# Two local attention blocks: the last tile's roots on VectorE, a new order for tiles 2 and 3, and one copy moved from ScalarE to VectorE

## The chip, the cores and the metric

The kernel runs on the 8 cores of one Trainium2 chip, each with its own share of the batch and the same program. The metric is the device time of the slowest core, in microseconds (us); lower is better.

## What is computed

The reference runs four parts one after the other, each with a layer norm and a residual around it: a 16-head attention, two layers of local attention with a gated feed-forward, a delta-rule mixer, and a quantised feed-forward. The change touches only the two local layers. Each core has 512 tokens of width 128 there. Cut to what matters, one layer is:

```python
h = shift_token(x)
q, k, v = split(h @ wqkv)                 # 8 heads of 64
q = l2norm(q) * qs                        # t / |t|, per head and token
k = l2norm(k) * ksc
q, k = rotary_xpos(q, k)
# local_attention, windows of 64 tokens and the window before:
sim = einsum('bhwid,bhwjd->bhwij', bq, bk)
sim = where(mask, -max, sim)
attn = softmax(sim, axis=-1)
out = einsum('bhwij,bhwjd->bhwid', attn, bv)
x = x + out @ wo
# then a layer norm and a gated feed-forward on x
```

## The kernel before

`local_block` holds one local layer. Its 512 tokens are NT = 4 tiles of 128 tokens, t = 0 to 3. Every engine runs a list of steps written out by hand, one order for each engine, and steps of different engines are tied by counting semaphores. An instruction that waits holds everything behind it on its engine. The block ends with a join of all engines, and the second layer is the same code once more.

The steps of a tile t, with their engine:

- `project(t)` (TensorE): q and k of the tile into two PSUM banks. `square(t)` (ScalarE), `rotate(t)`, `rotate_swapped(t)`, `sum_squares(t)` (VectorE): the products with the rotary tables, and the squared norms in `sums`.
- `add_swap(t)` (GpSimd, line 1159): adds the two rotary products, 1024 elements a partition. It waits for `rotate_swapped(t)` alone.
- `roots`: turns `sums` into inverse square roots, 16 numbers a partition. First comes line 791, a maximum with a small number as TENSOR_SCALAR; behind it come the steps. For tiles 0 to 2 it is VectorE's, with the eight instructions of `rsqrt_steps` (lines 104 to 111). For tile 3 it is GpSimd's, between its `add_swap(3)` and `scale(3)`, with the twelve of `rsqrt_plain_steps` and line 791 before them.
- `scale(t)` (GpSimd, line 1166): k times its root. It waits for the roots and for `add_swap(t)`.
- `turn_qk(t)` (TensorE, line 841): eight transposes. `copy_qk(t)` (ScalarE): two copies of 512 elements. `score(t)` (TensorE, line 873): masks and scores, into banks 4 and 5 for even t and 0 and 1 for odd t.
- `maxima(t)` (VectorE, lines 1234 and 1235): the largest score of each head and its product with the root. `exponential(t)` (ScalarE, line 1079): eight instructions. `denominators(t)` (VectorE, lines 1243 and 1245): sums and reciprocals.
- `turn_probs(t)` (TensorE, line 887): eight transposes of the probabilities, back into the tile's score banks. `copy_probs(t)`: copies them to `pT`, 1024 elements. Tile 1's is VectorE's (line 1216), tiles 0 and 2 are ScalarE's (line 1095), and so is tile 3's, in two halves.
- `weigh(t)` (TensorE, line 909): probabilities times v into bank AV, which is one for all tiles. `scale_out(t)` (VectorE, line 1253) empties it, and `weigh(t)` waits for `scale_out(t - 1)`.
- `turn_out(t)`, `copy_out(t)` (VectorE, line 1221), `project_out(t)` (TensorE, line 929), `residual(t)` (VectorE, line 1259): the output projection. `project_out(0)` writes bank 5, one of tile 2's score banks, and so waits until tile 2's probabilities are copied.

`score(3)` writes the banks of tile 1's probabilities and waits for `copy_probs(1)`. The orders around the change are in the diff below.

Of the kernel before, what the change touches and what calls it, by code (L numbers as in the profile page):

```python
# [6 lines left out]
ALU = mybir.AluOpType  # L7
# [5 lines left out]
I32 = mybir.dt.int32  # L13
# [4 lines left out]
NT = S // P  # L18
# [48 lines left out]
def link(eng, count, ins):  # L67

    up(count, ins)
    eng.wait_ge(count.sem, count.n)  # L70
# [30 lines left out]
def rsqrt_steps(dve, c, v, y, t, done=None, gain=1.0):  # L101
# [11 lines left out]
        last.then_inc(done, 1)  # L113
    else:
        link(dve, c, last)


def rsqrt_plain_steps(pool, c, v, y, t, done):

    link(pool, c, pool.tensor_scalar(y.bitcast(I32), v.bitcast(I32), -0.5, float(MAGIC), ALU.mult, ALU.add))  # L120
    for first, (scale, shift) in ((True, (1.0, -10.0 / 3.0)), (False, (-0.5, 1.5))):
        link(pool, c, pool.tensor_tensor(t[0], y, y, ALU.mult))
        link(pool, c, pool.tensor_tensor(t[0], t[0], v, ALU.mult))
        link(pool, c, pool.tensor_scalar(t[1], t[0], scale, shift, ALU.mult, ALU.add))
        if first:
            link(pool, c, pool.tensor_tensor(t[1], t[1], t[0], ALU.mult))
            link(pool, c, pool.tensor_scalar(t[1], t[1], 0.375, 5.0 * 0.375, ALU.mult, ALU.add))
            link(pool, c, pool.tensor_tensor(y, y, t[1], ALU.mult))
    pool.tensor_tensor(y, y, t[1], ALU.mult).then_inc(done, 1)


def rsqrt_power(pool, m, ready, done, v, y):
# [589 lines left out]
def local_block(m, ctx, phase, l):  # L722
# [27 lines left out]
        "h_done down_ready y_done next_ready x_done set_pool set_dve tables z_done bias_done "  # L750
        "exp_half turned_half copied_half p_copied_1 f_measured f_rooted "
        "late_copied")
    chain, pool_chain = Count(phase.one("dve")), Count(phase.one("pool"))
    w, x, y = m.layer[l], m.x, m.y
    h_in, h_f, h_scaled, r_row = (sb(n, [P, S]) for n in ("h_in", "h_f", "h_scaled", "r_row"))
    rot, swap, sq = sb("rot", [P, NT, 2, INNER]), sb("swap", [P, 2, 2, INNER]), sb("sq", [P, 2, 2, INNER])
# [16 lines left out]
    SC = lambda t: 4 if t % 2 == 0 else 0  # L773
    scores = lambda t: ps[:, SC(t):SC(t) + 2, :].rearrange("p a (c k) -> p (a c) k", c=4)
    heads = lambda a: a.rearrange("p j (h d) -> p j h d", h=H1)
    POOL_ROOTS = 3


    WARM_IN, WARM_DOWN, WARM_NEXT = 1, 8 if last_layer else 2, (4, 6)
# [14 lines left out]
    with nc.Block() as block:  # L794
# [12 lines left out]
        def _(pe):  # L807
# [82 lines left out]
            def weigh(t):  # L890
                if t == 0:
                    pe.wait_ge(s.past_loaded, 16 * (2 * NT - 1))
                    pe.wait_ge(s.product, 3 * NT + 3)
                    pe.wait_ge(s.squared, NT)
                else:
                    pe.wait_ge(s.o_scaled, t)
                if t == NT - 1:
                    pe.wait_ge(s.copied_half, 1)
                elif t == 1:
                    pe.wait_ge(s.p_copied_1, 1)  # L900
                else:
                    pe.wait_ge(s.p_copied, t // 2 + 1)
                for a in range(2):
                    if a and t == NT - 1:
                        pe.wait_ge(s.p_copied, NT - 1)
                    for c in range(4):
                        head = slice((2 * c + a) * HD1, (2 * c + a + 1) * HD1)
                        for half, values in enumerate((past, v)):
                            last = pe.matmul(ps[64 * half:64 * half + 64, AV, head],
                                             pT[:, t % 2, a, c, 64 * half:64 * half + 64], values[:, t, head],  # L910
                                             start=True, stop=True)
                last.then_inc(s.weighed, 1)
# [9 lines left out]
            def project_out(t):  # L922
                pe.wait_ge(s.o_copied, t + 1)
                if t == 0:
                    pe.wait_ge(s.p_copied, 2)
                elif t == 2:
                    pe.wait_ge(s.res_done, 1)
                for c in range(4):
                    last = pe.matmul(ps[:, RES[t], 0:P], oT[:, c, tile(t)], w.wo[:, c, :], start=c == 0, stop=c == 3)
                last.then_inc(s.res_ready, 1)  # L930
# [67 lines left out]
            weigh(0)  # L998
            score(2)
            turn_probs(1)  # L1000
            turn_out(0)
            turn_qk(3)
            turn_probs(2)
            score(3)
            weigh(1)
            project_out(0)
            weigh(2)
            turn_out(1)
# [34 lines left out]
        def _(act):  # L1043
# [89 lines left out]
            copy_probs(0)  # L1133
            copy_qk(2)
            exponential(1)
            exponential(2)
            copy_qk(3)
            copy_probs(2)
            exponential(3)
            copy_probs(3)  # L1140
            if first:
# [13 lines left out]
        @block.gpsimd  # L1155
        def _(pool):
            def add_swap(t):
                pool.wait_ge(s.product, 3 * (t + 2))
                pool.tensor_tensor(rot[:, t, :, :], rot[:, t, :, :], swap[:, t % 2, :, :],  # L1159
                                   ALU.add).then_inc(s.added, 1)  # L1160

            def scale(t):
                pool.wait_ge(s.roots, t + 1)
                pool.wait_ge(s.added, t + 1)
                part = rot[:, t, 1, :].rearrange("p (h d) -> p h d", d=HD1)
                pool.tensor_tensor(part, part, root[:, t, H1:].unsqueeze(2).to_broadcast([P, H1, HD1]),  # L1166
                                   ALU.mult).then_inc(s.scaled, 1)

            pool.memset(past[0:64, 0, :], 0.0).then_inc(s.set_pool, 1)
            pool.memset(kT[:, :, 0:WIN], 0.0).then_inc(s.set_pool, 1)  # L1170
            pool.memset(scratch[:], 0.0).then_inc(s.set_pool, 1)
            if first:
                norm.invert_half(m, pool, 1, 1)
            for t in range(NT):
                add_swap(t)
                if t >= POOL_ROOTS:
                    roots(pool, pool_chain, rsqrt_plain_steps, (root_t[:, 2, :], root_t[:, 3, :]), t)
                scale(t)
            for t in range(NT):

                pool.wait_ge(s.res_done, t + 1)
                pool.tensor_tensor(y_plus[:, t, :], y[:, t, :], w.b2_row[:], ALU.add).then_inc(s.bias_done, 1)
                if t % 2:
                    pair = slice(t - 1, t + 1)
                    pool.wait_ge(s.f_measured, t // 2 + 1)
                    pool.tensor_tensor(f_root[:, pair], f_var[:, pair], m.minus_half[:].to_broadcast([P, 2]),
                                       ALU.pow).then_inc(s.f_rooted, 1)
            if last_layer:
                for h in range(2):
                    norm.invert_half(m, pool, h, h + 1)  # L1190
                norm_next.invert_half(m, pool, 0, 1)

        @block.vector
        def _(dve):
# [18 lines left out]

            def copy_probs(t):
                dve.wait_ge(s.p_turned, t + 1)
                dve.tensor_copy(pT[:, t % 2, :, :, :].rearrange("p a c k -> p (a c k)"),
                                ps[:, SC(t):SC(t) + 2, :].rearrange("p a c -> p (a c)")).then_inc(s.p_copied_1, 1)

# [131 lines left out]
            maxima(1)  # L1350
            rotate_swapped(3)
            sum_squares(3)
            denominators(0)
            maxima(2)
            scale_out(0)
            copy_probs(1)
            copy_out(0)
            denominators(1)
            denominators(2)
            maxima(3)  # L1360
            scale_out(1)
            residual(0)
            scale_out(2)
            copy_out(1)
# [992 lines left out]
```

## Time and profile before

| | us |
|---|---|
| median of 2 runs | 302.01 (301.55 to 302.48) |
| the profiled execution, its own time | 300.85 |
| its span on the slowest core, core 6 | 299.1 |
| spans of the 8 cores | 296.6 to 299.1 |

The profile records one execution. Its span runs from the first to the last instruction of a core; the execution's own time has some more around it. Over the whole span of core 6 TensorE's matmuls are busy 84%, VectorE 69%, ScalarE 48% and GpSimd 35%. The local blocks begin at 94.0 and 153.3 us, and the delta block behind them at 214.7 us. A timeline row gives the start, the duration, the engine, the line, the operation, what it writes and reads, and how many instructions are merged in it. A row by windows gives, for a stretch, its length and then the busy time and the count of instructions of each engine, TensorE's granted clock as a share of full speed, and the DMA's share.

### The profile page before, as it was taken

How to read it: one execution, taken by the hardware profiler on the slowest of the kernel's cores; microseconds unless marked ns; L12 is line 12 of the kernel's file. 1: busy time of each engine (PE TensorE's matmuls, PEld its weight loads, DVE VectorE, ACT ScalarE, POOL GpSimd, SP SyncE). 2: the span in 40 equal slices, each digit the busy share in tenths (PEclk: the TensorE clock that was granted, in tenths of full speed). 3: DMA queues.
4: the chain of work that ended last, by engine and by line, in shares of the span. 5: the costliest groups of instructions: out<-in, count | busy, mean ns of one | idle time of the engine just before them, and what ended most of it. 6: DMA issues, size and time to landing. Idle time of an engine off the chain costs nothing. (4 is left out here: it accounts for less than half of the span.)

```text
span 299.1 us, 7297 instructions; the slowest of 8 cores (296.6 to 299.1 us)
## 1 busy us (share of the span) xinstructions
PE 250.4 (84%) x2846; PEld 193.6 (65%) x2846; DVE 207.1 (69%) x550; ACT 142.7 (48%) x297; POOL 103.8 (35%) x160
## 2 busy tenths in 40 slices
PE   4999999999986975699988776999697967769892
PEld 4667666677653444478763565888685966658782
DVE  5488676762138999948759999778779885325835
ACT  2779666666521647755526468734237213002030
POOL 6911546667013355700314555020341240001301
PEclk9999999999999999989999979999996567555887
DMA  4568458000000220000003100000000000000001
GB/s 116 166 164 284 115 145 261 2 0 3 2 0 1 66 57 2 3 1 2 0 2 92 32 3 0 4 0 2 2 0 2 2 1 4 4 5 2 0 0 35
DMA packets 11154, 11.85 MB, mean 40 GB/s; under 512 B 4976, under 2 KB 7920, under 8 KB 11120
## 3 DMA queue, kind: packets, MB, share of 16 engines
q1 hardware_dynamic: 10832, 11.13, 13.5%
q8 instruction: 22, 0.36, 0.5%
q10 hardware_dynamic: 288, 0.26, 0.3%
q14 instruction: 12, 0.10, 0.1%
HBM read 8.77 MB, written 0.26 MB: 30 GB/s over the span
## 5 line engine op out<-in xcount | busy, mean ns | idle before, releaser
L635 DVE TENSOR_REDUCE a_negm<-ps 128x2 f32<-128x1024 f32 x32 | 38.0, 1220 | 14.0 <-PE ps L338 13.8
L521 ACT ACTIVATE a_prob<-ps 128x512 f32<-128x512 f32 x64 | 34.1, 605 | 9.2 <-PE ps L360 9.2
L204 PE MATMUL ps<-ident 128*128 128x128 f32 x146 | 22.2, 308 | 7.8 <-DMA ident<-in_ident 4.0
L360 PE MATMUL ps<-a_qx,a_kz 128*128 128x256 f32 x128 | 25.5, 305 | 1.9 <-ACT a_prob L521 1.4
L204 PEld LDWEIGHTS ps<-ident 128*128 128x128 f32 x146 | 20.9, 222 | 9.1 <-DMA ident<-in_ident 4.0
L1079 ACT ACTIVATE b_prob<-ps,b_low_scaled,b_root 128x128 f32<-128x128 f32 x64 | 23.2, 477 | 5.5 <-DVE b_low_scaled L1235 5.5
L360 PEld LDWEIGHTS ps<-a_qx,a_kz 128*128 128x128 f32 x128 | 19.8, 189 | 7.0 <-ACT a_prob L521 4.0
L1159 POOL TENSOR_TENSOR b_rot<-b_rot,b_swap 128x1024 f32<-128x1024 f32 x8 | 18.9, 2366 | 14.7 <-DVE b_swap L1211 14.7
L338 PE MATMUL ps<-a_kz,a_qg 128*128 128x512 f32 x64 | 22.1, 427 | 0.5 <-DVE a_kz L665 0.4
L366 PE MATMUL ps<-a_prob,a_va 128*32 128x256 f32 x256 | 17.9, 385 | 0.0
L814 PE MATMUL ps<-b_wqkv,b_h_in 128*128 128x512 f32 x32 | 15.5, 605 | 1.6 <-DVE b_h_in L1324 1.0
L1557 PE MATMUL ps<-c_w_taps,c_xp 128*128 128x256 f32 (+1 forms) x64 | 15.0, 407 | 1.4 <-ACT c_xp L1844 1.4
L841 PE MATMUL ps<-ident,b_rot 128*128 128x128 f32 x64 | 9.8, 303 | 6.4 <-POOL b_rot L1166 6.3
L841 PEld LDWEIGHTS ps<-ident,b_rot 128*128 128x128 f32 x64 | 7.8, 154 | 10.8 <-POOL b_rot L1166 10.8
L1557 PEld LDWEIGHTS ps<-c_w_taps,c_xp 128*128 128x128 f32 x64 | 13.0, 261 | 2.6 <-ACT c_xp L1844 1.6
L338 PEld LDWEIGHTS ps<-a_kz,a_qg 128*128 128x128 f32 x64 | 9.7, 188 | 7.1 <-issue 4.5
L887 PE MATMUL ps<-ident,b_prob 128*128 128x128 f32 x56 | 9.5, 320 | 5.0 <-ACT b_prob L1079 5.0
L1234 DVE TENSOR_REDUCE b_low<-ps 128x8 f32<-128x1024 f32 x8 | 9.8, 1221 | 4.5 <-PE ps L873 4.5
L1166 POOL TENSOR_TENSOR b_rot<-b_rot,b_root 128x512 f32<-128x512 f32 x8 | 8.3, 1042 | 12.0 <-DVE b_root L111 11.8
L887 PEld LDWEIGHTS ps<-ident,b_prob 128*128 128x128 f32 x56 | 7.6, 165 | 6.2 <-ACT b_prob L1079 6.2
L1200 DVE TENSOR_TENSOR b_rot<-ps,b_direct 128x1024 f32<-128x1024 f32 (+1 forms) x10 | 10.1, 1007 | 2.0 <-PE ps L814 1.7
L604 POOL CAST a_m_pad<-a_negm 128x8 bf16<-128x8 f32 x8 | 1.7, 218 | 27.3 <-DVE a_negm L635 27.3
(359 smaller groups left out, 630.3 us busy)
## 6 DMA issues: line engine op xcount, KB each, us to landing
b_past<-b_v SPq DMA_DIRECT2D x14, 128.0 KB, 2.4
b_wqkv<-in_b_wqkv SPq DMA_DIRECT2D x2, 768.0 KB, 9.2
c_w_taps<-in_c_taps SPq DMA_DIRECT2D x1, 768.0 KB, 4.6
b_w<-in_b_w SPq DMA_DIRECT2D x2, 341.0 KB, 9.0
b_wo<-in_b_wo SPq DMA_DIRECT2D x2, 256.0 KB, 8.9
b_direct<-in_b_direct SPq DMA_DIRECT2D x2, 256.0 KB, 4.8
b_swap<-in_b_swap SPq DMA_DIRECT2D x2, 256.0 KB, 5.1
a_kz<-a_kg SPq DMA_DIRECT2D x8, 64.0 KB, 2.0
```

Source lines behind the costliest of these rows:

```text
L204: pe.matmul(m.ps[:, bank, at:at + P], m.ident[:], m.ident[:], start=True, stop=True)
L338: pe.matmul(out, qg[:, g, tile(qt)], kz[:, g, j + i, :], start=True, stop=True).then_inc(s.scored, 1)
L360: last = pe.matmul(ps[:, EX + k % 3, half(i)], kz[:, g, j, tile(2 * pair + i)], qx[:, v, :], start=True, stop=True)
L366: return pe.matmul(ps[rows(j, QUAD), OUT, 0:HALF], va[:, kt, GH * (v // 2) + j, :], prob[:, q % 3, j, half(i)], start=kt == 0, stop=kt == ...
L521: act.activation(prob[:, q % 3, j, :], ps[:, EX + exp_item(e) % 3, :], ACT.Exp).then_inc(s.act_served, 1)
L635: dve.tensor_reduce(negm[:, g, qt, j:j + 2], ps[:, bank:bank + 2, :], AX.X, ALU.max, negate=True).then_inc(s.dve_served, 1)
L814: last = pe.matmul(ps[:, bank + i, :], h_in[:, tile(t)], w.wqkv[:, i * INNER:(i + 1) * INNER], start=True, stop=True)
L841: last = pe.transpose(ps[:, bank, tile(c)], rot[:, t, j, tile(c)], m.ident[:])
L887: last = pe.transpose(ps[:, SC(t) + a, tile(c)], prob[:, t % 2, a, c, :], m.ident[:])
L1079: last = act.activation(prob[:, t % 2, a, c, :], scores(t)[:, at, :], ACT.Exp, bias=low_scaled[:, t % 2, at:at + 1], scale=root[:, t, head ...
L1159: pool.tensor_tensor(rot[:, t, :, :], rot[:, t, :, :], swap[:, t % 2, :, :], ALU.add).then_inc(s.added, 1)
L1557: last = pe.matmul(to, xp[:, at:at + P], w.taps[:, k, columns], start=k == 0, stop=k == TAPS - 1)
```

## The change

`roots` of tile 3 moves from GpSimd to VectorE, behind `sum_squares(3)`, in the form that the other tiles use; `rsqrt_plain_steps` goes. On TensorE `turn_qk(3)` and `score(3)` come ahead of `turn_out(0)` and `turn_probs(2)`. On ScalarE `copy_qk(3)` comes ahead of `exponential(2)`. `copy_probs(2)` moves from ScalarE to VectorE, and `copy_probs(1)` there ahead of `scale_out(0)`; `maxima(3)` comes ahead of `denominators(2)` and `copy_out(0)`. The waits follow: `p_copied_1` now counts VectorE's copies of tiles 1 and 2, `p_copied` ScalarE's of tiles 0 and 3.

```diff
--- before.py
+++ after.py
@@ -113,20 +113,6 @@
         last.then_inc(done, 1)
     else:
         link(dve, c, last)
-
-
-def rsqrt_plain_steps(pool, c, v, y, t, done):
-
-    link(pool, c, pool.tensor_scalar(y.bitcast(I32), v.bitcast(I32), -0.5, float(MAGIC), ALU.mult, ALU.add))
-    for first, (scale, shift) in ((True, (1.0, -10.0 / 3.0)), (False, (-0.5, 1.5))):
-        link(pool, c, pool.tensor_tensor(t[0], y, y, ALU.mult))
-        link(pool, c, pool.tensor_tensor(t[0], t[0], v, ALU.mult))
-        link(pool, c, pool.tensor_scalar(t[1], t[0], scale, shift, ALU.mult, ALU.add))
-        if first:
-            link(pool, c, pool.tensor_tensor(t[1], t[1], t[0], ALU.mult))
-            link(pool, c, pool.tensor_scalar(t[1], t[1], 0.375, 5.0 * 0.375, ALU.mult, ALU.add))
-            link(pool, c, pool.tensor_tensor(y, y, t[1], ALU.mult))
-    pool.tensor_tensor(y, y, t[1], ALU.mult).then_inc(done, 1)
 
 
 def rsqrt_power(pool, m, ready, done, v, y):
@@ -750,7 +736,7 @@
         "h_done down_ready y_done next_ready x_done set_pool set_dve tables z_done bias_done "
         "exp_half turned_half copied_half p_copied_1 f_measured f_rooted "
         "late_copied")
-    chain, pool_chain = Count(phase.one("dve")), Count(phase.one("pool"))
+    chain = Count(phase.one("dve"))
     w, x, y = m.layer[l], m.x, m.y
     h_in, h_f, h_scaled, r_row = (sb(n, [P, S]) for n in ("h_in", "h_f", "h_scaled", "r_row"))
     rot, swap, sq = sb("rot", [P, NT, 2, INNER]), sb("swap", [P, 2, 2, INNER]), sb("sq", [P, 2, 2, INNER])
@@ -773,7 +759,6 @@
     SC = lambda t: 4 if t % 2 == 0 else 0
     scores = lambda t: ps[:, SC(t):SC(t) + 2, :].rearrange("p a (c k) -> p (a c) k", c=4)
     heads = lambda a: a.rearrange("p j (h d) -> p j h d", h=H1)
-    POOL_ROOTS = 3
 
 
     WARM_IN, WARM_DOWN, WARM_NEXT = 1, 8 if last_layer else 2, (4, 6)
@@ -896,13 +881,13 @@
                     pe.wait_ge(s.o_scaled, t)
                 if t == NT - 1:
                     pe.wait_ge(s.copied_half, 1)
-                elif t == 1:
-                    pe.wait_ge(s.p_copied_1, 1)
+                elif t:
+                    pe.wait_ge(s.p_copied_1, t)
                 else:
-                    pe.wait_ge(s.p_copied, t // 2 + 1)
+                    pe.wait_ge(s.p_copied, 1)
                 for a in range(2):
                     if a and t == NT - 1:
-                        pe.wait_ge(s.p_copied, NT - 1)
+                        pe.wait_ge(s.p_copied, 2)
                     for c in range(4):
                         head = slice((2 * c + a) * HD1, (2 * c + a + 1) * HD1)
                         for half, values in enumerate((past, v)):
@@ -922,7 +907,7 @@
             def project_out(t):
                 pe.wait_ge(s.o_copied, t + 1)
                 if t == 0:
-                    pe.wait_ge(s.p_copied, 2)
+                    pe.wait_ge(s.p_copied_1, 2)
                 elif t == 2:
                     pe.wait_ge(s.res_done, 1)
                 for c in range(4):
@@ -998,11 +983,11 @@
             weigh(0)
             score(2)
             turn_probs(1)
-            turn_out(0)
             turn_qk(3)
-            turn_probs(2)
             score(3)
             weigh(1)
+            turn_out(0)
+            turn_probs(2)
             project_out(0)
             weigh(2)
             turn_out(1)
@@ -1133,9 +1118,8 @@
             copy_probs(0)
             copy_qk(2)
             exponential(1)
+            copy_qk(3)
             exponential(2)
-            copy_qk(3)
-            copy_probs(2)
             exponential(3)
             copy_probs(3)
             if first:
@@ -1173,8 +1157,6 @@
                 norm.invert_half(m, pool, 1, 1)
             for t in range(NT):
                 add_swap(t)
-                if t >= POOL_ROOTS:
-                    roots(pool, pool_chain, rsqrt_plain_steps, (root_t[:, 2, :], root_t[:, 3, :]), t)
                 scale(t)
             for t in range(NT):
 
@@ -1213,6 +1195,8 @@
 
             def copy_probs(t):
                 dve.wait_ge(s.p_turned, t + 1)
+                if t >= 2:
+                    dve.wait_ge(s.weighed, t - 1)
                 dve.tensor_copy(pT[:, t % 2, :, :, :].rearrange("p a c k -> p (a c k)"),
                                 ps[:, SC(t):SC(t) + 2, :].rearrange("p a c -> p (a c)")).then_inc(s.p_copied_1, 1)
 
@@ -1350,15 +1334,17 @@
             maxima(1)
             rotate_swapped(3)
             sum_squares(3)
+            roots(dve, chain, rsqrt_steps, root_t[:, 1, :], 3)
             denominators(0)
             maxima(2)
+            copy_probs(1)
             scale_out(0)
-            copy_probs(1)
+            denominators(1)
+            maxima(3)
             copy_out(0)
-            denominators(1)
+            scale_out(1)
+            copy_probs(2)
             denominators(2)
-            maxima(3)
-            scale_out(1)
             residual(0)
             scale_out(2)
             copy_out(1)
```

## Rows read from the trace of the kernel before

**Rows 1.** The page's head: the span of the slowest core.

```profile
span 299.1 us, 7297 instructions; the slowest of 8 cores (296.6 to 299.1 us)
```

**Rows 2.** The spans of all cores, with the mean granted clock of TensorE; core 7.

```profile
core 7: 298.9 us, clock 0.900
```

**Rows 3.** Timeline, VectorE, second block, core 6; [idle before <- what ended it].

```profile
177.74 1.21 DVE L1226 TENSOR_REDUCE b_sums<-b_sq 128x16 f32<-128x1024 f32 x1
178.86 1.21 DVE L1243 TENSOR_REDUCE b_den<-b_prob 128x8 f32<-128x1024 f32 x1
180.11 0.20 DVE L1245 RECIPROCAL b_rden<-b_den 128x8 f32<-128x8 f32 x1
180.77 1.23 DVE L1234 TENSOR_REDUCE b_low<-ps 128x8 f32<-128x1024 f32 x1 [0.46 <-PE ps L873]
...
182.11 0.69 DVE L1253 TENSOR_TENSOR b_o<-ps,b_rden 128x512 f32<-128x512 f32 x1
182.82 1.22 DVE L1216 COPY b_pT<-ps 128x1024 f32<-128x1024 f32 x1
...
188.49 1.23 DVE L1234 TENSOR_REDUCE b_low<-ps 128x8 f32<-128x1024 f32 x1 [0.93 <-PE ps L873]
...
189.84 0.69 DVE L1253 TENSOR_TENSOR b_o<-ps,b_rden 128x512 f32<-128x512 f32 x1
...
191.84 0.69 DVE L1253 TENSOR_TENSOR b_o<-ps,b_rden 128x512 f32<-128x512 f32 x1 [0.97 <-PE ps L909]
```

**Rows 4.** Timeline, VectorE, second block: roots of tile 0, then of tile 2.

```profile
161.42 0.16 DVE L791 TENSOR_SCALAR b_sums<-b_sums 128x16 f32<-128x16 f32 x1
...
173.31 0.30 DVE L791 TENSOR_SCALAR b_sums<-b_sums 128x16 f32<-128x16 f32 x1
173.65 0.17 DVE L104 TENSOR_SCALAR b_root<-b_sums 128x16 int32<-128x16 int32 x1
...
175.20 1.22 DVE L1234 TENSOR_REDUCE b_low<-ps 128x8 f32<-128x1024 f32 x1
```

**Rows 5.** Timeline, GpSimd, second block.

```profile
158.62 2.36 POOL L1159 TENSOR_TENSOR b_rot<-b_rot,b_swap 128x1024 f32<-128x1024 f32 x1 [4.55 <-DVE b_swap L1211]
...
171.21 2.37 POOL L1159 TENSOR_TENSOR b_rot<-b_rot,b_swap 128x1024 f32<-128x1024 f32 x1 [1.49 <-DVE b_swap L1211]
175.36 1.04 POOL L1166 TENSOR_TENSOR b_rot<-b_rot,b_root 128x512 f32<-128x512 f32 x1 [1.78 <-DVE b_root L111]
177.90 2.37 POOL L1159 TENSOR_TENSOR b_rot<-b_rot,b_swap 128x1024 f32<-128x1024 f32 x1 [1.50 <-DVE b_swap L1211]
```

**Rows 6.** Timeline, TensorE, second block.

```profile
181.69 1.09 PE L887 MATMUL ps<-ident,b_prob 128*128 128x128 f32 x8 [1.04 <-ACT b_prob L1079]
...
187.26 1.10 PE L873 MATMUL ps<-b_kT,b_qT 64*64 64x128 f32 x32
...
189.38 1.16 PE L929 MATMUL ps<-b_wo,b_oT 128*128 128x128 f32 x8
190.58 0.27 PE L909 MATMUL ps<-b_past,b_pT 128*64 128x64 f32 x1
```

**Rows 7.** Timeline, ScalarE, second block: exponential(2), eight instructions.

```profile
182.23 2.90 ACT L1079 ACTIVATE b_prob<-ps,b_low_scaled,b_root 128x128 f32<-128x128 f32 x8 [0.60 <-DVE b_low_scaled L1235]
```

**Rows 8.** First block: VectorE on core 7, on core 6; busy by windows, core 6.

```profile
118.73 1.21 DVE L1226 TENSOR_REDUCE b_sums<-b_sq 128x16 f32<-128x1024 f32 x1
...
133.21 0.69 DVE L1253 TENSOR_TENSOR b_o<-ps,b_rden 128x512 f32<-128x512 f32 x1 [1.12 <-issue]
...
118.81 1.21 DVE L1226 TENSOR_REDUCE b_sums<-b_sq 128x16 f32<-128x1024 f32 x1
...
134.87 0.69 DVE L1253 TENSOR_TENSOR b_o<-ps,b_rden 128x512 f32<-128x512 f32 x1 [1.12 <-issue]
...
122.90:126.60 3.70, 1.47 (x12) 0.99 (x10) 3.67 (x6) 2.90 (x8) 2.55 (x8) 1.00 0.01 2
126.60:130.00 3.40, 3.40 (x20) 2.64 (x22) 1.57 (x3) 1.73 (x3) 0.00 (x0) 0.51 0.00 0
```

## The prediction

> **What bounds the kernel now.** I read the page's head first for the span that a prediction has to be added to [rows 1], then the spans of the cores: the time is that of the slowest, and another core is within 0.2 us of it [rows 2]. The change touches one stage, which runs twice, once in each local block: from the sum of squares of tile 3 to the weighing of tile 2. I call the start of that sum zero and give all times below as offsets from it. VectorE's timeline of the second block comes next [rows 3], since the stage runs there at full clock, then the same engine's roots [rows 4], GpSimd's timeline [rows 5], TensorE's [rows 6] and ScalarE's [rows 7], and last the first block on the cores 6 and 7 side by side [rows 8].
>
> What is to be seen: VectorE is busy almost throughout. It stands idle only ahead of maxima(2) (0.46 us) and maxima(3) (0.93 us), both for TensorE's scores, and then for weigh(2), which ends in scale_out(2) at 191.84, offset 14.10 [rows 3]. weigh(2) starts at 190.58, offset 12.84, as soon as scale_out(1) has emptied its bank [rows 3, 6]. scale_out(1) stands in VectorE's queue behind maxima(3), which waits for score(3). So the path is: roots of tile 3 on GpSimd, scale(3), turn_qk(3), its copies, the turn of tile 2, score(3), maxima(3), scale_out(1), weigh(2), scale_out(2). Behind scale_out(2) both engines run a fixed order that the change leaves alone, so the start of scale_out(2) is the mark by which I price it. In the first block it stands at 14.48 on core 7 (133.21 less 118.73) and at 16.06 on core 6 (134.87 less 118.81), whose granted clock was 0.51 for 3.4 us of the stage [rows 8].
>
> **What the change does to VectorE.** It adds nine small instructions for the roots of tile 3, and one copy of 1024 elements, copy_probs(2). It takes nothing off VectorE. Without any stall the roots cost 1.75 us: 0.16 for the first, 0.04 to the second (from 173.61, where the first ends for tile 2, to 173.65), and 1.55 for the other eight (173.65 to 175.20) [rows 4].
>
> The stall is the choice that carries this prediction. The first of the nine (line 791, a TENSOR_SCALAR) takes 0.16 us for tile 0 and 0.30 us for tile 2 [rows 4]. For tile 0 GpSimd's addition of swapped halves had ended before it (158.62 plus 2.36 is 160.98, against 161.42). For tile 2 GpSimd was still in it, from 171.21 for 2.37 us, to 173.58, and line 791 ended at 173.61 [rows 4, 5]. So the instruction seems held until GpSimd's ends. For tile 3 it would be issued at offset 1.12 (where denominators(0) now starts, 178.86 less 177.74), while GpSimd's addition runs from 0.16 to 2.53 (177.90 plus 2.37) [rows 3, 5]. Held, it ends at 2.56 and not at about 1.3. The two readings are: held to the end, roots over at 2.59 plus 1.55, or 4.15; or merely 0.13 us longer beside GpSimd, over at about 3.0. I take the first, because the end of the instruction follows GpSimd's by 0.03 us, and all four cases in the trace (tiles 1 and 2 of both blocks) look alike. The Trainium skill's "SBUF — State Buffer", section "Who interferes with whom", speaks against the change in the same way: a tensor_scalar of VectorE in a two-port mode and a GpSimd instruction lock one port pair for a whole instruction, and the later one fully blocks. By that rule the roots cost 3.0 us of VectorE, by the other reading 1.9; the trace, with 0.30 us against 0.16, agrees but tests only a wait of 0.28 us.
>
> **The sum along VectorE's queue** (spacings from start to start in rows 3, the next instruction starting 0.08 before the last one's end). Roots over at 4.15. denominators(0): 1.25 for the reduction and 0.12 for the reciprocal, to 5.52. maxima(2) 1.34, to 6.86; its scores were there at 3.03 [rows 3]. copy_probs(1) 1.14 (1.22 less 0.08), to 8.00. scale_out(0) 0.61 (0.69 less 0.08), to 8.61. denominators(1) 1.37, to 9.98. maxima(3) 1.34, to 11.32. copy_out(0) 0.60, an estimate from scale_out's 0.69 for the same 512 elements, to 11.92. scale_out(1) 0.61, to 12.53. copy_probs(2) 1.22, its end at 13.75.
>
> Is each input there? GpSimd's scale(3) starts 0.16 after the roots' successor (175.36 against 175.20) and takes 1.04: 4.31 to 5.35 [rows 4, 5]. turn_qk(3) takes 1.1, as the other group of eight transposes does, to about 6.5; two copies of ScalarE follow, by an estimate from VectorE's 0.69 for as many elements to 7.3 at the latest; exponential(2) then runs 2.90, to about 10.2 [rows 3, 6, 7]. score(3) waits for copy_probs(1), whose end is 8.08, and takes 1.10, and by an estimate 0.3 for its masks, to 9.5 [rows 6]: ahead of maxima(3) at 9.98, with 0.3 us to spare after the hand-over. weigh(1) and turn_out(0) fill TensorE to 11.2, the turn of tile 2 (1.09) to 12.3: ahead of copy_probs(2) at 12.53, by 0.2. So nothing but VectorE's own queue sets these times, and that is the new bound. The copy that leaves ScalarE saves nothing, since ScalarE is waiting in either kernel.
>
> Then project_out(0), which now stands on copy_probs(2), since it writes a bank of that tile, and is queued ahead of weigh(2) on TensorE: 13.80 plus 1.08 (1.16 long, overlapping its successor) is 14.88 for weigh(2). It was 12.84. scale_out(2) follows 1.26 later (191.84 less 190.58), at 16.14 [rows 3, 6]. residual(0) and denominators(2) go in the gap.
>
> Against the mark: second block 16.14 less 14.10, 2.04 us later. First block on core 7: 16.14 less 14.48, 1.66 later; on core 6, 16.14 less 16.06, 0.08 later, as the new order has GpSimd's chain and the slow transposes off its path [rows 3, 8]. At full clock the first block's mark is 0.38 behind the second's today (14.48 against 14.10), for a cause that the rows don't show; if it recurs in a queue that is now the bound, it costs 0 to 0.4, and I count 0.
>
> Core 7 ends at 298.9 plus 3.7, or 302.6; core 6 at 299.1 plus 2.1, or 301.2 [rows 1, 2]. The slowest core goes from 299.1 to 302.6, 3.5 later. The profiled execution took 300.85, 1.75 more than its span, so its successor would take 304.35; the median of the runs shown is 302.01, 1.16 above that execution, and gives **305.5 us**.
>
> **The rivals.**
> - *No stall.* VectorE's line 791 is only 0.13 us longer. Roots over 1.1 to 1.3 earlier, weigh(2) at about 13.6: 0.8 late in the second block, 0.4 in the first on core 7. For it: the wait was never seen longer than 0.3 us. Against it: the ends that coincide. Core 7 at 300.1, 1.0 above 299.1: 303.0 us.
> - *The clock falls in the stage.* TensorE will be idle from about 4.4 to 5.4, 6.5 to 8.1 and 12.3 to 13.8. In the first block core 6 fell to the lower level (0.51 granted, 1.2 GHz) behind 3.7 us in which TensorE was busy for 1.47, and core 7 did not fall in that stage, though its queue is the same; it cost 16.06 less 14.48, or 1.58 us [rows 8]. In the new order a fall over score(3) and the turn of tile 2 would eat the 0.3 and 0.2 us to spare first, so 1.0 to 1.6 a block, up to 3.2 in all: 306.5 to 308.7 us.
> - *Faster: the exponential of tile 3 sets the end.* An exponential starts 0.12 after the instruction behind its maxima on VectorE (182.23 against 182.11): for tile 3 now at 189.96, offset 12.22, in the new order at 11.44 [rows 3, 7]. If the tail hung on it by way of turn_probs(3) and weigh(3), core 7 would win 0.8 in each block, and core 6 over 2: core 7 at 297.3, so 300.2 us. This decides only if weigh(2) is not late. Against it: the exponential now ends at 12.22 plus 2.90, or 15.12, while VectorE comes to denominators(3), its first reader there, only behind scale_out(2) and copy_out(1), at 14.10 plus 1.2, or 15.3.
> - *Nothing changes.* That needs the added 3.0 us of roots and 1.1 of copy to fall into the 1.39 us of idle on VectorE. They don't fit, so this has little chance.
>
> **How the numbers follow.** Forecast case (304.3 to 306.5 us): 0.53. Clock falls: 0.17. No stall: 0.17. Faster by the exponential: 0.08. Other, either side: 0.05. The range leaves out the faster case and the end of the clock case: 302.6 to 308.4 us. About 2%, 6.0 us, is what a measurement of this kernel can tell from no change. Slower by over 2% needs above 308.05: the upper end of the clock case, 0.07. Faster by over 2% needs below 296, beyond every case worked out: 0.02. Within 2%: 0.91.
>
> **What would show it.** On VectorE's timeline: line 791 for tile 3 some 1.4 us long, ending 0.03 after GpSimd's addition (stall right), or 0.3 (wrong). No idle on VectorE from there to the end of copy_probs(2); maxima(3) at 9.98 without a wait. project_out(0) released by VectorE's copy_probs(2), and weigh(2) right behind it. scale_out(2) at 16.1 in both blocks, and scale_out(3) as far behind it as before. Wrong would be scale_out(2) at or below 14.1, or a tail behind it that shrinks, or a difference that arises outside the two blocks.

## The result, and the profile after

| | before | after |
|---|---|---|
| median, us | 302.07 (10 runs) | 307.23 (11 runs) |
| ratio to before | | 1.0163 (95%: 1.0133 to 1.0193) |
| profiled execution, span of the slowest core | 299.1 | 303.8 |
| VectorE busy, instructions | 207.1, 550 | 214.2, 570 |

The changed kernel is slower, by 4.9 us by the ratio. The forecast was 305.5 us, 3.5 over before, in a range of 302.6 to 308.4, and a chance of 0.91 for less than 2% either way. The range holds the measured 307.23, but the band of the forecast case (304.3 to 306.5) does not: 307.23 lies in the band of the rival on the clock (306.5 to 308.7), which had 0.17.

The head of the page and the spans of cores 4 and 7, which answer to [rows 1, 2]:

```profile
span 303.8 us, 7289 instructions; the slowest of 8 cores (301.6 to 303.8 us)
...
PE 251.5 (83%) x2846; PEld 194.9 (64%) x2846; DVE 214.2 (71%) x570; ACT 140.4 (46%) x295; POOL 98.5 (32%) x136
...
PEclk9999999999999997999999997999995567555887
```

```profile
core 4: 302.0 us, clock 0.913
...
core 7: 303.8 us, clock 0.897
```

VectorE's timeline in the first block on core 7, which answers to [rows 3, 4, 8] (start, duration, engine, line, operation, out and in, [idle before <- what ended it]). Line 791 is line 776 now, and lines 1210, 1227, 1218, 1200, 1237 and 1205 are the sum of squares, the denominators, the maxima, copy_probs, scale_out and copy_out:

```profile
118.62 1.21 DVE L1210 TENSOR_REDUCE b_sums<-b_sq 128x16 f32<-128x1024 f32 x1
119.86 1.32 DVE L776 TENSOR_SCALAR b_sums<-b_sums 128x16 f32<-128x16 f32 x1
121.21 0.17 DVE L104 TENSOR_SCALAR b_root<-b_sums 128x16 int32<-128x16 int32 x1
...
122.77 1.21 DVE L1227 TENSOR_REDUCE b_den<-b_prob 128x8 f32<-128x1024 f32 x1
...
124.13 1.22 DVE L1218 TENSOR_REDUCE b_low<-ps 128x8 f32<-128x1024 f32 x1
...
125.46 1.22 DVE L1200 COPY b_pT<-ps 128x1024 f32<-128x1024 f32 x1
126.60 0.68 DVE L1237 TENSOR_TENSOR b_o<-ps,b_rden 128x512 f32<-128x512 f32 x1
127.20 1.21 DVE L1227 TENSOR_REDUCE b_den<-b_prob 128x8 f32<-128x1024 f32 x1
...
128.56 1.22 DVE L1218 TENSOR_REDUCE b_low<-ps 128x8 f32<-128x1024 f32 x1
...
129.89 0.68 DVE L1205 COPY b_oT<-ps 128x512 f32<-128x512 f32 x1
130.49 0.68 DVE L1237 TENSOR_TENSOR b_o<-ps,b_rden 128x512 f32<-128x512 f32 x1
131.09 1.22 DVE L1200 COPY b_pT<-ps 128x1024 f32<-128x1024 f32 x1
132.22 1.21 DVE L1227 TENSOR_REDUCE b_den<-b_prob 128x8 f32<-128x1024 f32 x1
...
134.77 0.69 DVE L1237 TENSOR_TENSOR b_o<-ps,b_rden 128x512 f32<-128x512 f32 x1 [0.86 <-PE ps L894]
```

GpSimd's addition and scale(3) on the same core, which answer to [rows 5], and TensorE's turn_qk(3), the masks of score(3), the turn of tile 2 and project_out(0), which answer to [rows 6]:

```profile
118.78 2.36 POOL L1143 TENSOR_TENSOR b_rot<-b_rot,b_swap 128x1024 f32<-128x1024 f32 x1 [1.50 <-DVE b_swap L1193]
122.93 1.04 POOL L1150 TENSOR_TENSOR b_rot<-b_rot,b_root 128x512 f32<-128x512 f32 x1 [1.78 <-DVE b_root L111]
```

```profile
124.02 1.09 PE L826 MATMUL ps<-ident,b_rot 128*128 128x128 f32 x8 [0.16 <-POOL b_rot L1150]
126.74 0.39 PE L844 MATMUL ps<-b_mask,b_eye_two 64*128 64x512 bf16 x2 [1.62 <-DVE b_pT L1200]
...
129.66 1.04 PE L872 MATMUL ps<-ident,b_prob 128*128 128x128 f32 x8
132.45 1.13 PE L914 MATMUL ps<-b_wo,b_oT 128*128 128x128 f32 x8 [1.75 <-DVE b_pT L1200]
```

Read as offsets from 118.62: line 776 is issued at 1.24 and held for 1.32 us, to 121.18, 0.04 behind the end of GpSimd's addition (118.78 plus 2.36). On all 8 cores and in both blocks it takes 1.31 or 1.32 us and ends 0.03 to 0.04 us behind that addition. The roots are over at 4.15, maxima(3) starts at 9.94 without a wait, copy_probs(2) at 12.47, project_out(0) at 13.83 "<-DVE b_pT", and scale_out(2) at 16.15. The forecast had 4.15, 9.98, 12.53, 13.80 and 16.14. VectorE has no idle longer than 0.1 us from the sum of squares to the end of copy_probs(2). The second block's mark is 16.15 or 16.16 on the cores 0, 2, 3, 4 and 6, so the 0.38 us by which the two blocks differed before (14.48 and 14.10) did not come back.

(In some executions of every kernel TensorE of some cores is granted only 0.81 of its clock from about 101 us on, which makes the time 5 us or more longer, so ratios are taken from the others, three runs have too few of those for a ratio, and the cores 4 and 5, which had it, are left out of two profiles below.)

What the forecast had too small is in the other marks. On 7 of the 16 block executions of this profile scale_out(2) stands 0.6 to 1.6 us later than 16.15. Core 7's second block is one of them (TensorE's score(3), busy by windows with TensorE's granted clock third from the end, and VectorE's sum of squares, maxima(3) and scale_out(2)):

```profile
186.28 1.98 PE L858 MATMUL ps<-b_kT,b_qT 64*64 64x128 f32 x32
...
181.90:185.70 3.80, 1.25 (x10) 0.85 (x8) 3.73 (x6) 1.98 (x5) 1.04 (x1) 1.00 0.00 0
185.70:189.10 3.40, 3.36 (x52) 2.60 (x53) 2.62 (x4) 1.90 (x6) 0.00 (x0) 0.50 0.02 5
...
177.62 1.21 DVE L1210 TENSOR_REDUCE b_sums<-b_sq 128x16 f32<-128x1024 f32 x1
...
188.39 1.22 DVE L1218 TENSOR_REDUCE b_low<-ps 128x8 f32<-128x1024 f32 x1 [0.74 <-PE ps L858]
...
195.23 0.69 DVE L1237 TENSOR_TENSOR b_o<-ps,b_rden 128x512 f32<-128x512 f32 x1 [0.86 <-PE ps L894]
```

TensorE was busy for 1.25 of 3.80 us, then its clock fell to 0.50, the lower of its two levels (1.2 GHz), score(3) took 1.98 us where it takes 1.10, maxima(3) waited 0.74 us for it, and scale_out(2) came at 17.61. The idle stretches are the same where no fall came: on core 0, second block, and on core 2, first block, TensorE stands idle from 4.4 to 5.4 and from 6.5 to 8.1 just as here, and the mark is 16.16. So a fall comes behind the idle, but not each time.

### The profile page after: what moved, and what is told of

The parts are those of the page before. It is cut to its first block and busy times, and to the rows that moved or that the text cites. A ratio compares the mean times of both kernels' runs of the same rounds, so it can differ in the third digit from the quotient of the medians.

```text
span 303.8 us, 7289 instructions; the slowest of 8 cores (301.6 to 303.8 us)
## 1 busy us (share of the span) xinstructions
PE 251.5 (83%) x2846; PEld 194.9 (64%) x2846; DVE 214.2 (71%) x570; ACT 140.4 (46%) x295; POOL 98.5 (32%) x136
## 5 line engine op out<-in xcount | busy, mean ns | idle before, releaser
L621 DVE TENSOR_REDUCE a_negm<-ps 128x2 f32<-128x1024 f32 x32 | 38.0, 1220 | 14.0 <-PE ps L324 13.8
L346 PEld LDWEIGHTS ps<-a_qx,a_kz 128*128 128x128 f32 x128 | 19.8, 189 | 7.0 <-ACT a_prob L507 4.1
L1143 POOL TENSOR_TENSOR b_rot<-b_rot,b_swap 128x1024 f32<-128x1024 f32 x8 | 18.9, 2359 | 14.7 <-DVE b_swap L1193 14.7
L1164 POOL TENSOR_TENSOR b_y_plus<-y,b_b 128x128 f32<-128x128 f32 x8 | 3.5, 454 | 29.1 <-DVE y L1243 29.1
L914 PE MATMUL ps<-b_wo,b_oT 128*128 128x128 f32 x64 | 9.0, 284 | 3.9 <-DVE b_pT L1200 3.5
L872 PE MATMUL ps<-ident,b_prob 128*128 128x128 f32 x56 | 7.7, 277 | 4.2 <-ACT b_prob L1064 4.2
L1040 ACT ACTIVATE b_sq<-ps 128x1024 f32<-128x1024 f32 x6 | 6.2, 1026 | 10.1 <-PE ps L799 10.1
```

What stands on the lines that cost most here:

```text
L346: last = pe.matmul(ps[:, EX + k % 3, half(i)], kz[:, g, j, tile(2 * pair + i)], qx[:, v, :], start=True, stop=True)
L621: dve.tensor_reduce(negm[:, g, qt, j:j + 2], ps[:, bank:bank + 2, :], AX.X, ALU.max, negate=True).then_inc(s.dve_served, 1)
```

## The experiments

The mark is the start of scale_out(2) less the start of the sum of squares of tile 3. Where one number is given, it is that of cores whose clock did not fall between the two; a fall that came just ahead of the stage does not count as one. The twelve runs were made in three groups of four, each group on a chip of its own with the kernel before beside it. On the second chip (`e5` to `e8`) TensorE's granted clock was 0.81 from 101 to 105 us on in all four profiles, so that all stages are longer there. The kernel before has its marks at 15.26 and 15.08 at that clock (cores 4 and 5 of `r0_before_again`), against 14.48 and 14.10 at full clock.

**1. The roots behind denominators(0)**, `e1_roots_late`:

```diff
             sum_squares(3)
-            roots(dve, chain, rsqrt_steps, root_t[:, 1, :], 3)
             denominators(0)
+            roots(dve, chain, rsqrt_steps, root_t[:, 1, :], 3)
             maxima(2)
```

> The changed kernel with one swap on VectorE: denominators(0) ahead of the roots of tile 3. Offsets count from the start of the sum of squares of tile 3. Theory (line 791 is held until GpSimd's addition for tile 3 ends at 2.53, and VectorE's queue bounds the stage): denominators(0) fills 1.12 to 2.49, line 791 falls back from 1.3 to 0.16-0.2 us, the roots are over at 4.24 where denominators(0) and the roots together took until 5.52, and scale_out(2) moves from 16.15 to 14.9 on cores without a fall of the clock. Time 2.5 us under the changed kernel, ratio to before about 1.008. Rival 1 (line 791 is long because it reads sums fresh from the reduction, or from the wait ahead of it): it may also be short here, so this run alone doesn't tell it; the next one does. Rival 2 (TensorE or ScalarE bounds the stage): scale_out(2) stays within 0.3 of 16.15, ratio 1.016.

Ratio to before 1.0074 (1.0034 to 1.0115). VectorE's timeline on core 3, first block, and GpSimd's addition:

```profile
118.41 1.21 DVE L1210 TENSOR_REDUCE b_sums<-b_sq 128x16 f32<-128x1024 f32 x1
119.53 1.21 DVE L1227 TENSOR_REDUCE b_den<-b_prob 128x8 f32<-128x1024 f32 x1
...
120.90 0.12 DVE L776 TENSOR_SCALAR b_sums<-b_sums 128x16 f32<-128x16 f32 x1
...
122.63 1.22 DVE L1218 TENSOR_REDUCE b_low<-ps 128x8 f32<-128x1024 f32 x1
...
127.06 1.22 DVE L1218 TENSOR_REDUCE b_low<-ps 128x8 f32<-128x1024 f32 x1
...
133.48 0.69 DVE L1237 TENSOR_TENSOR b_o<-ps,b_rden 128x512 f32<-128x512 f32 x1 [0.86 <-PE ps L894]
...
118.57 2.37 POOL L1143 TENSOR_TENSOR b_rot<-b_rot,b_swap 128x1024 f32<-128x1024 f32 x1 [1.49 <-DVE b_swap L1193]
```

Line 776 takes 0.12 us, maxima(2) starts at 4.22 and maxima(3) at 8.65. scale_out(2) is at 15.07 or 15.08 on all eight cores in both blocks, 1.08 earlier than in the changed kernel; of the 1.3 us that VectorE wins, 0.2 goes to a wait of copy_out(0) for TensorE. Rival 2 falls. No core's clock fell in the stage, and TensorE no longer stands idle from 6.5 to 8.1; in 10 of the 16 block executions the clock had fallen 0.9 to 1.3 us ahead of it and was back by 2.5, which left the mark where it is.

**2. GpSimd's addition held back until the roots are made**, `e2_addition_held`:

```diff
                 pool.wait_ge(s.product, 3 * (t + 2))
+                if t == NT - 1:
+                    pool.wait_ge(s.roots, NT)
```

> The changed kernel, but GpSimd's addition for tile 3 waits until VectorE has made the roots of tile 3, so that nothing of GpSimd runs beside them; line 791 still stands right behind the sum of squares. Theory (held by GpSimd's instruction): line 791 takes 0.16-0.2 us, the roots are over at 2.9 and not at 4.15. The addition then runs from 3.1 to 5.4, scale(3) to 6.6, and score(3) and maxima(3) hang on TensorE and ScalarE: scale_out(2) at about 16.0. Rival (fresh sums or the wait ahead make it long): line 791 stays at 1.3 us, and scale_out(2) goes to 17 or more.

VectorE on core 1, first block, and GpSimd's addition:

```profile
119.36 1.21 DVE L1212 TENSOR_REDUCE b_sums<-b_sq 128x16 f32<-128x1024 f32 x1
120.60 0.17 DVE L776 TENSOR_SCALAR b_sums<-b_sums 128x16 f32<-128x16 f32 x1
...
122.37 1.21 DVE L1229 TENSOR_REDUCE b_den<-b_prob 128x8 f32<-128x1024 f32 x1
...
129.33 1.22 DVE L1220 TENSOR_REDUCE b_low<-ps 128x8 f32<-128x1024 f32 x1 [1.08 <-PE ps L858]
...
122.60 2.35 POOL L1145 TENSOR_TENSOR b_rot<-b_rot,b_swap 128x1024 f32<-128x1024 f32 x1 [4.57 <-DVE b_root L111]
```

Line 776 stands right behind its producer as in the changed kernel and takes 0.17 us. So neither the fresh sums nor the wait ahead of it make it long, and GpSimd's instruction beside it does. The mark was 16.44 or 16.45 where 16.0 was expected: maxima(3) waited 1.08 us for score(3), which came late behind scale(3), and copy_out(0), scale_out(1) and copy_probs(2) follow it without idle. Its one execution that can be compared took 305.8 us; the clock fell in the stage in 8 of its 16 block executions.

**3. TensorE's idle stretches filled with spare matmuls**, `e3_fill_idle`:

```diff
             turn_probs(1)
+            keep_warm(m, pe, OUT, 6)
             turn_qk(3)
+            keep_warm(m, pe, OUT, 10)
             score(3)
```

> The changed kernel with 6 spare matmuls behind turn_probs(1) and 10 behind turn_qk(3) on TensorE, into a bank that is free there, to fill its idle stretches in the stage. What it computes is unchanged. In the changed kernel scale_out(2) starts at 16.15 on undisturbed cores but at 16.8 to 17.7 on others, where the granted clock was 0.5 in or just behind the stage. Theory (the idle stretches bring the low clock): no stretch at 0.5 from offset 6 to 16 on any core, scale_out(2) at 16.15 to 16.3 on all cores in both blocks, and the time 0.5 to 1.5 us under the changed kernel (ratio about 1.012-1.014). Rival (the falls come from elsewhere, or the spare matmuls hold up turn_qk(3) or score(3)): scatter as before, or 16.3 to 17 on all cores, ratio 1.016 or more.

TensorE on core 0, first block: the spare matmuls (line 190) and score(3).

```profile
123.19 1.50 PE L190 MATMUL ps<-ident 128*128 128x128 f32 x12
...
125.41 2.40 PE L190 MATMUL ps<-ident 128*128 128x128 f32 x20
...
128.06 1.10 PE L858 MATMUL ps<-b_kT,b_qT 64*64 64x128 f32 x32
```

Half of the theory held: no core's clock fell between offsets 0 and 16, where it had fallen in seven block executions of the changed kernel; three falls came at 16.2 or later. But the matmuls held up score(3): the mark was 16.82 to 16.84 in 7 of the 16 block executions, 0.68 late, and in the other 9, where the clock was low just ahead of the stage or at its start, it was 17.3 to 18.2. It took 306.6 and 306.7 us beside 300.9 to 301.6 of before, no better than the changed kernel. As a remedy it fails.

**4. weigh(2) ahead of project_out(0)**, `e4_weigh_first`:

```diff
-            project_out(0)
             weigh(2)
+            project_out(0)
             turn_out(1)
```

> The changed kernel with weigh(2) ahead of project_out(0) on TensorE. Theory: weigh(2) starts at 13.8 behind copy_probs(2), not at 14.88, so scale_out(2) starts at 15.07. But TensorE's work behind it grows by the 1.08 of project_out(0), and it had only 0.25 to 0.35 us to spare ahead of scale_out(3), so a block gets shorter by 0.3 at most: ratio 1.014 to 1.016. Rival (the tail behind scale_out(2) is fixed, as my prediction took it): the whole 1.08 a block is kept, 2.2 us, ratio 1.009.

Ratio 1.0208 (1.0181 to 1.0235), worse than both expectations, though its interval overlaps that of the changed kernel. VectorE on core 1, first block, where the sum of squares starts at 119.70: residual(0), scale_out(2).

```profile
135.82 0.29 DVE L1243 TENSOR_TENSOR y<-y,ps 128x128 f32<-128x128 f32 x1 [1.06 <-PE ps L914]
136.03 0.68 DVE L1237 TENSOR_TENSOR b_o<-ps,b_rden 128x512 f32<-128x512 f32 x1
```

residual(0) stands ahead of scale_out(2) in VectorE's queue and waits for project_out(0), 1.06 us now. The mark is 16.32 and not 15.07, and the clock fell in the stage in 8 of the 16 block executions. An order changed on one engine alone moved the wait to the other.

**5. project_out(0) into a bank that is free**, `e5_other_bank` on the chip at 0.81, and `r2_other_bank` on the third chip:

```diff
-    RES = (5, 4, 5, OUT)
+    RES = (TQ, 4, 5, OUT)
...
                 if t == 0:
-                    pe.wait_ge(s.p_copied_1, 2)
+                    pe.wait_ge(s.q_copied, NT)
                 elif t == 2:
+                    pe.wait_ge(s.p_copied_1, 2)
                     pe.wait_ge(s.res_done, 1)
```

> The changed kernel, but project_out(0) writes the bank that turn_qk(3) has left (it waits for the copy of tile 3's q), so it no longer stands on copy_probs(2). Theory (weigh(2) is late by project_out(0), whose wait for copy_probs(2) holds TensorE's queue): project_out(0) runs ahead of 13.8, weigh(2) starts at 13.8 right behind copy_probs(2), scale_out(2) moves from 16.15 to 15.07 on cores without a fall of the clock, and this time the tail keeps its length, since TensorE's work is done earlier and not later: 1.08 a block, 2.2 us in all under the changed kernel, ratio about 1.009. Rival (TensorE or VectorE finds another bound at once, such as residual(0) or denominators(2)): scale_out(2) stays above 15.8, ratio 1.014 to 1.018.

> The changed kernel with project_out(0) in the bank that turn_qk(3) has left, again, so as to stand beside the changed kernel in one call. Theory: 1.08 us a block under the changed kernel at full clock (scale_out(2) at 15.07), 1.3 at a clock of 0.81 (15.7), so 0.7 to 0.9% of the time. Rival (falls of the clock eat the gain): medians within 0.4% of the changed kernel.

Ratio 1.0051 (1.0035 to 1.0066), and 1.0102 (1.0064 to 1.0139) beside 1.0175 (1.0141 to 1.0208) of the changed kernel on the same chip. VectorE on core 2 of `r2_other_bank`, first block: the sum of squares, copy_probs(2), scale_out(2).

```profile
119.19 1.21 DVE L1211 TENSOR_REDUCE b_sums<-b_sq 128x16 f32<-128x1024 f32 x1
...
131.68 1.21 DVE L1201 COPY b_pT<-ps 128x1024 f32<-128x1024 f32 x1
...
134.32 0.68 DVE L1238 TENSOR_TENSOR b_o<-ps,b_rden 128x512 f32<-128x512 f32 x1
```

The mark is 15.12 to 15.14, 1.02 earlier. So the wait of project_out(0) for copy_probs(2) was a second cost of the move, 1.0 us a block. The falls stay: in 5 of the 16 block executions the clock fell at 7.9 to 8.6, and the mark was 16.5 to 16.7. At 0.81 the mark is 15.7, only 0.4 and 0.6 behind the kernel before, where it is 0.65 and 1.03 behind at full clock; this fits the smaller ratio there.

**6. Both**, `e6_late_and_bank` and `r3_late_and_bank`:

> Both edits: the roots of tile 3 behind denominators(0), and project_out(0) into the bank that turn_qk(3) has left. Theory: the two gains add. With the roots late alone scale_out(2) stood at 15.07 and no core fell to the low clock in the stage; less 1.08 it is at 14.0, against 14.10 and 14.48 in the kernel before, so the blocks together are 0.5 us shorter than before on undisturbed cores: ratio 0.995 to 1.000. Rival (they don't add, since TensorE's own work from the turn of tile 2 on is the next bound): 14.4 to 15.0, ratio 1.001 to 1.007.

> Both edits again: the roots of tile 3 behind denominators(0), and that bank. Theory: at full clock scale_out(2) at 14.0 in both blocks, so ratio to before 0.995 to 1.000; at 0.81, as measured, 14.7 and ratio 0.996. Rival: another chip or clock takes the gain away, ratio above 1.001.

Ratio 0.9963 (0.9945 to 0.9981) on the chip at 0.81, 0.9986 (0.9955 to 1.0018) on the third. VectorE on core 2 of `r3_late_and_bank`, second block: the sum of squares, copy_probs(2), scale_out(2).

```profile
175.91 1.21 DVE L1211 TENSOR_REDUCE b_sums<-b_sq 128x16 f32<-128x1024 f32 x1
...
187.32 1.22 DVE L1201 COPY b_pT<-ps 128x1024 f32<-128x1024 f32 x1
...
189.97 0.68 DVE L1238 TENSOR_TENSOR b_o<-ps,b_rden 128x512 f32<-128x512 f32 x1
```

The gains add: 14.04 to 14.06 in both blocks, against 14.48 and 14.10 of before, and 14.7 to 15.1 at 0.81 against 15.26 and 15.08; and no fall of the clock in the stage. This version beats the changed kernel clearly, and the kernel before on one of two chips; on the other the difference is within the error.

**7. The new order and the moved copies, roots on GpSimd**, `e7_order_and_copy` (the first hunks of the change undone, and the roots taken off VectorE), on the chip at 0.81:

```diff
                 add_swap(t)
+                if t >= 3:
+                    roots(pool, pool_chain, rsqrt_plain_steps, (root_t[:, 2, :], root_t[:, 3, :]), t)
                 scale(t)
...
             sum_squares(3)
-            roots(dve, chain, rsqrt_steps, root_t[:, 1, :], 3)
```

> The changed kernel with the roots of tile 3 back on GpSimd: the new order and the moved copies alone. Theory: scale(3) ends at 7.27 as before, but copy_qk(3) now stands ahead of exponential(2) on ScalarE and holds it until 9.0, so the turn of tile 2 starts at 12.0, copy_probs(2) at 13.2, and scale_out(2) at 16.8 in both blocks, later than in the changed kernel (16.15), although VectorE has 3.0 us less to do. Rival (what costs in the change is VectorE's load alone): without the roots scale_out(2) comes 1 to 3 us earlier than 16.15.

316.94 us beside 308.82 of before. ScalarE on core 4, second block, where the sum of squares starts at 183.91: the second copy of copy_qk(3), and exponential(2).

```profile
192.53 0.60 ACT L1067 ACTIVATE b_kT<-ps 128x512 f32<-128x512 f32 x1
193.02 2.89 ACT L1078 ACTIVATE b_prob<-ps,b_low_scaled,b_root 128x128 f32<-128x128 f32 x8
```

exponential(2) starts at 9.11 behind copy_qk(3), where 9.0 was expected, so the order needs the early roots. The mark, expected at 16.8 for full clock, is 17.8 here in the 3 block executions without a fall in the stage, 18.8 to 19.8 in the other 13. The kernel before stands at 15.26 and 15.08 at this clock. By itself the order is the worst of all that were tried, 1.026 times before, though that rests on one execution.

**8. The roots alone**, `e8_roots_alone`:

```diff
             sum_squares(3)
+            roots(dve, chain, rsqrt_steps, root_t[:, 1, :], 3)
             denominators(0)
...
-                if t >= POOL_ROOTS:
-                    roots(pool, pool_chain, rsqrt_plain_steps, (root_t[:, 2, :], root_t[:, 3, :]), t)
```

> The kernel before with one edit: the roots of tile 3 on VectorE, right behind the sum of squares; order and copies as before. Theory: line 791 is held to 2.53 again (1.3 us), maxima(2) ends at 6.9, turn_qk(3) waits behind turn_out(0) on TensorE until 8.2, copy_qk(3) on ScalarE waits for exponential(2) until 9.9, score(3) ends at 12.2, and scale_out(2) starts at 15.6: 1.1 and 1.5 us later than before in the two blocks, ratio about 1.008. Rival (the roots are what the stage waits for, so making them earlier helps): scale_out(2) at or below 14.1, ratio below 1.000.

Ratio 1.0163 (1.0140 to 1.0186), twice what I expected. VectorE and TensorE on core 3, second block, where the sum of squares starts at 183.04: line 791, turn_out(0), turn_qk(3), scale_out(2).

```profile
184.29 1.30 DVE L791 TENSOR_SCALAR b_sums<-b_sums 128x16 f32<-128x16 f32 x1
...
190.63 1.12 PE L919 MATMUL ps<-ident,b_o 128*128 128x128 f32 x4 [2.48 <-DVE b_o L1251]
191.54 1.91 PE L841 MATMUL ps<-ident,b_rot 128*128 128x128 f32 x8
...
200.03 0.69 DVE L1251 TENSOR_TENSOR b_o<-ps,b_rden 128x512 f32<-128x512 f32 x1 [1.01 <-PE ps L909]
```

Line 791 was held for 1.3 us again. Earlier roots don't help: with the old order turn_qk(3) stands behind turn_out(0), which waited 2.48 us for VectorE, and copy_qk(3) behind exponential(2), which VectorE's stall has made late too. What I had not counted is the clock: TensorE stands idle from about 5 to 7.6, and in all 16 block executions its clock fell in the stage, at 6.3 to 9.0. How much of the ratio that is, this run can't show. So this run has no undisturbed mark; its marks are 17.0 to 18.8.

**9. Both kernels again**, `r0_before_again` and `r1_after_again`:

> The kernel before, unchanged, for its trace in the same call as the three others. Where the granted clock is full outside the falls, scale_out(2) stands at 14.5 and 14.1 from the sum of squares of tile 3 in the two blocks. Where it is 0.81, as on the chip of the last four runs, TensorE's share of the path gets longer: 14.8 to 15.4.

> The changed kernel, unchanged. Theory (its stage is bound by VectorE's queue and then by TensorE's project_out(0) and weigh(2), 2.35 us of TensorE at full clock): scale_out(2) at 16.15 at full clock, and at 16.5 to 17.1 at 0.81; ratio 1.010 to 1.018. Beside its own first result of 1.016 a clock of 0.81 should bring it nearer to the kernel before, whose path there holds more of TensorE's work. Rival (the 1.6% comes from outside the two blocks): blocks as told, but the delta block behind them starts no later than the blocks' sum explains, and takes over 1 us longer than in the kernel before of the same call.

The changed kernel's ratio was 1.0175. Its marks were 16.15 or 16.16 in the 8 undisturbed block executions and 17.6 to 18.7 in the other 8; before again it was 14.5 to 14.7 and 14.1 to 14.3, with 17.2 and 17.3 on two cores. The rival on the delta block falls: on average over the cores it took 83.6 us in the changed kernel and 83.5 in the kernel before.

Counted over the two profiles of each of the two kernels, and over one profile of each of the experiments at full clock whose marks change by the fall alone (block executions with the mark over 0.3 us late by a fall in the stage):

| kernel | late by the clock | late by, us | idle of TensorE of about 1 us and more, offsets, where the clock had not fallen before it |
|---|---|---|---|
| before | 4 of 28 | 1.6 to 2.8 | 5.6 to 7.3 |
| changed | 15 of 32 | 0.6 to 2.5 | 4.4 to 5.4; 6.5 to 8.1; 12.1 to 13.8 |
| addition held | 8 of 16 | 1.2 to 1.6 | 4.4 to 6.8; 12.5 to 14.1 |
| weigh(2) first | 8 of 16 | 1.4 to 1.6 | 4.4 to 5.4; 6.5 to 8.1; 12.1 to 13.8 |
| other bank | 5 of 16 | 1.4 to 1.6 | 4.4 to 5.4; 6.5 to 8.1 |
| roots late | 0 of 16 | | 4.4 to 5.5; 11.2 to 12.8 |
| roots late and bank | 0 of 12 | | 4.4 to 5.5 |

In the changed kernel 12 of the falls began at offsets 7.5 to 8.8, and 3 at 15.0 to 15.2, in or behind its two longest idle stretches. The kernels without a fall there, that of run 3 among them, are those in which TensorE is not idle for 0.5 us at a time between 5.5 and 11. So the falls go with that idle; what decides between two block executions with the same idle isn't shown.

## Why the prediction was right, and where it fell short

- **Line 791 held by GpSimd**: shown. 1.32 us beside GpSimd's addition (1.31 to 1.32 on all cores), 0.17 with the addition held back, 0.12 with the roots later. It was issued at 1.24 and not at 1.12, since it waits for the sums to be written; its end, 2.56, is as forecast. The Trainium skill's "SBUF — State Buffer", section "Who interferes with whom", has a VectorE instruction in a two-port mode fully blocked where GpSimd's was issued first. The trace agrees: 1.32 us, ending 0.04 us behind GpSimd's, and 0.17 us in run 2 without GpSimd; in which mode line 776 runs no row shows.
- **VectorE's queue as the new bound**: shown, to 0.06 us at each step named above, and by run 1.
- **project_out(0) on copy_probs(2)**: shown by run 5, 1.0 us a block where the sum had 1.08.
- **The tail behind scale_out(2)**: as before on core 7: 18.45 us to the second block's start against 18.46, and 22.93 to the delta block's against 22.92. It was 0.4 to 0.6 us longer where the clock fell at 15.0 to 15.2.
- **The rivals**: no stall and nothing changes fell. So did faster by the exponential: in run 6, where weigh(2) is not late, the tail behind scale_out(2) has its old length too.
- **The clock**: this is the step that was mis-sized. I gave falls of the clock as a rival case with a chance of 0.17, at 1.0 to 1.6 us a block, and counted none in the forecast. They came in 15 of 32 block executions, 0.6 to 2.5 us each, on average 1.0 and 1.8 us a core in the two profiles against 0.5 and 1.1 in those of before: 0.5 and 0.7 us a core more. On core 7, which the forecast took for the end, they are more than the whole miss: its span was to be 302.6 us and was 303.8, its first mark was 16.15 as forecast, and its second 17.61, 1.47 late. The sum itself showed new idle of 1.6 and 1.5 us on TensorE.

That the range held the result is owed to the rival on the clock, whose band reaches above the forecast's own, and is in part luck.

Undisturbed, the two blocks are 1.67 and 2.05 us longer, 3.7 in all; 4.9 to 5.3 were measured. On the third chip nearly all of it can be followed. The average core is 4.6 us longer (302.4 against 297.8): 3.7 of the queue and 0.7 of the falls. The slowest of eight cores is 4.9 us longer (304.3 against 299.3), so that it is the slowest that counts adds 0.4. In the first pair of profiles the average core is 4.8 us longer (302.8 against 298.0): 4.2 in the marks, 0.2 in tails with a fall, and 0.6 in the delta block, less 0.2 ahead of the blocks.

What isn't settled is whether those 0.6 us are more than scatter. The delta block, to the end of the span, took 81.8 to 85.8 us from core to core in the four profiles of the two kernels. In that first pair the cores 2, 3, 6 and 7 were granted 0.81 for 32 to 37 us of it, in either kernel.

## What to carry to other kernels

Before moving a small tensor_scalar to VectorE, see what GpSimd runs at the moment when it would be issued: here its price was GpSimd's remaining time, and one swap in VectorE's order gave most of it back. When a copy changes engines, look for what waits for the bank that it frees; a different bank was worth 1.0 us here, about as much as the copy's 1.1. And an order with new idle stretches on TensorE can cost more than its undisturbed path: look at all cores and both blocks for falls of the clock, not only at the core that looks clean.

## What the runs showed that I had not expected

In the changed kernel the marks repeat to 0.02 us on all cores whose clock does not fall in the stage, so one profile of eight cores tells a step of 0.1 us that the times (0.3% and more) can't; in the kernel before they spread by 0.2 us, with a fall just ahead of the stage in every block execution that stands over 0.1 apart. Twelve of the fifteen falls in the changed kernel began within 1.3 us of the same place in the stage. Spare matmuls in front of score(3) took those falls away, and still cost 0.68 us a block or more. The roots alone, at a clock of 0.81, brought a fall in every block execution. And one of the chips granted 0.81 of TensorE's clock from about 102 us on in its four profiles; the kernel before took 308.8 us there, and 300.9 and 301.1 us on the two others where that did not happen.
